# A two-layer transformer on eight cores: paddings, masks and first steps of the opening put in another order

### Which function is being tuned?

```
x = L0_attn_x                                   # (8, 512, 256), one row of 8 per core
x = x + L0_attn(layernorm(x), gamma, beta, w_qkv)        # causal mask: k <= q
x = x + L0_ffn(layernorm(x), w_gate, w_up, w_down)       # fp4 quantise: x, weights, h
x = x + L1_attn(layernorm(x), Wq, bq, ..., Wo, bo)       # allowed = (j <= i) & (i - j < 64)
x = x + L1_ffn(layernorm(x), w_gate, w_up, w_down)       # silu(x wg) * (x wu) @ wd, weights int / 127
```

### What was edited?

The memset of the second key padding (`kpad.0.1`) goes from VectorE to GpSimd and gets a semaphore of its own. `masks.2` moves behind the first weight split on GpSimd (`wt.0.0`), and `masks.3` behind layer 0's last quantisation (`hq.2.3.7`). VectorE takes both normalisations and both affine steps ahead of the splits of the weights; ScalarE takes the second weight copy and the two copies of x ahead of its query paddings. The fillers of the opening go from 11, 5, 8 to 10, 3, 12.

```diff
--- before.py
+++ after.py
@@ -129,7 +129,7 @@
 
 ORDERS = {
     "PE": """
-warm.11@0 tp.0.0@4 warm.5@0 tp.0.1@1 warm.8@0 qk.0.0@0 v.0@4 qk.0.1@2 warm.3@3 tp.1.1@7 tp.1.0@4 warm.5@3 max.0.0.0@1
+warm.10@0 tp.0.0@4 warm.3@0 tp.0.1@1 warm.12@0 qk.0.0@0 v.0@4 qk.0.1@2 warm.3@3 tp.1.1@7 tp.1.0@4 warm.5@3 max.0.0.0@1
 max.0.0.1@5 max.0.1.0@2 max.0.1.1@0 wt.0.0@3 wt.0.1@7 negmax.0.0@6 max.0.2.0@5 max.0.2.1@2 negmax.0.1@4 qk.1.0@1
 max.0.3.0@4 negmax.0.2@0 qk.1.1@5 exp.0.0.0@6 exp.0.0.1@2 max.0.3.1@0 wt.1.0@3 exp.0.1.0@6 max.1.0.0@3 max.1.0.1@1
 pv.0.0.0@5 pv.0.0.1 wt.1.1@6 exp.0.2.0@3 exp.0.1.1@7 max.1.0.2@5 max.1.0.3@0 out.0.0@4 pv.0.1.0@3 pv.0.1.1
@@ -155,7 +155,7 @@
 dc.4.3 dc.4.4 dc.4.5
 """,
     "ACT": """
-kpad.1.1 w0.0 qpad.1.0 w0.1 tp.0.0 tp.0.1 qpad.1.1 qk.0.0 kpad.1.0 wq.0.4 v.0 qk.0.1 tpa.1.1 tpa.1.0 tp.1.1 tp.1.0
+kpad.1.1 w0.0 w0.1 tp.0.0 tp.0.1 qpad.1.0 qpad.1.1 qk.0.0 kpad.1.0 wq.0.4 v.0 qk.0.1 tpa.1.1 tpa.1.0 tp.1.1 tp.1.0
 wt.0.0 wt.0.1 wload.2 negmax.0.0 wth.0.0 negmax.0.1 wq.1.4 qk.1.0 negmax.0.2 wth.0.1 qk.1.1 exp.0.0.0 exp.0.0.1 wt.1.0
 exp.0.1.0 wth.1.0 wq.2.4 pv.0.0.1 wt.1.1 wload.3 exp.0.2.0 exp.0.1.1 wth.1.1 bload.0 pv.0.1.1 negmax.0.3 exp.0.2.1
 wt.2.0 negmax.1.0 bload.1 wload.4 wth.2.0 wq.3.4 pv.0.2.1 wt.2.1 exp.0.3.0 wth.2.1 exp.0.3.1 bsplit.0 bsplit.1 v.1
@@ -172,8 +172,8 @@
 h1.4.2 c.4.4 h1.4.3 c.4.5 h1.4.4 h1.4.5
 """,
     "DVE": """
-kpad.0.1 kpad.0.0 st.0.0 ag.0.0 ln.0.0.0 st.0.1 ag.0.1 ln.0.1.0 ln.0.0.1 w0.0 ln.0.1.1 tp.0.0 tp.0.1 w0.1 tp.0.1
-tp.0.0 st.1.1 wq.0.0 ag.1.1 st.1.0 wq.0.1 ln.1.1.0 ag.1.0 wq.0.2 qk.0.0 vpad.0 ln.1.0.0 wq.1.0 ln.1.1.1 ln.1.0.1
+kpad.0.0 st.0.0 ag.0.0 ln.0.0.0 st.0.1 ag.0.1 ln.0.1.0 ln.0.0.1 ln.0.1.1 tp.0.0 tp.0.1 w0.0 w0.1 tp.0.0
+tp.0.1 st.1.1 wq.0.0 ag.1.1 st.1.0 wq.0.1 ln.1.1.0 ag.1.0 wq.0.2 qk.0.0 vpad.0 ln.1.0.0 wq.1.0 ln.1.1.1 ln.1.0.1
 wq.1.1 wq.0.5 qk.0.1 wq.1.2 wq.0.6 max.0.0.0 max.0.0.1 max.0.1.0 max.0.1.1 max.0.2.0 max.0.2.1 wq.1.5 qk.1.0 wq.1.6
 wq.2.0 max.0.3.0 wq.2.1 wq.2.2 max.0.3.1 qk.1.1 max.1.0.0 max.1.0.1 wq.2.5 wq.2.6 max.1.0.2 max.1.0.3 wq.3.0 rcp.0.0
 wq.3.1 rcp.0.1 wq.3.2 out.0.0 out.0.1 max.1.1.0 max.1.1.1 max.1.1.2 wq.3.5 rcp.0.2 wq.3.6 max.1.1.3 max.1.2.0 wz.4
@@ -197,12 +197,12 @@
 h1.4.2 c.4.4 h1.4.3 c.4.5 h1.4.4 h1.4.5 dc.4.5
 """,
     "Pool": """
-masks.0 qpad.0.0 masks.1 ln.0.0.0 ln.0.1.0 masks.2 qpad.0.1 ln.1.1.0 wq.0.3 ln.1.0.0 masks.3 wq.0.7 tp.1.0 tp.1.1
-wq.1.3 wt.0.0 wq.1.7 wt.0.1 wq.2.3 wt.1.0 wq.2.7 wt.1.1 wq.3.3 out.0.0 out.0.1 wt.2.0 wt.2.1 wq.3.7 bsplit.0 out.0.2
+masks.0 qpad.0.0 masks.1 ln.0.0.0 ln.0.1.0 kpad.0.1 qpad.0.1 ln.1.1.0 wq.0.3 ln.1.0.0 wq.0.7 tp.1.0 tp.1.1
+wq.1.3 wt.0.0 masks.2 wq.1.7 wt.0.1 wq.2.3 wt.1.0 wq.2.7 wt.1.1 wq.3.3 out.0.0 out.0.1 wt.2.0 wt.2.1 wq.3.7 bsplit.0 out.0.2
 wt.3.0 out.0.3 wq.4.3 bsplit.1 lnF.1.0.0 lnF.1.1.0 wq.4.7 xq.1.0.3 wt.3.1 xq.1.0.7 wq.5.3 wt.4.0 xq.1.1.3 ints.0
 wq.5.7 u.1.0 out.1.0 xq.1.1.7 u.1.1 hq.1.0.3 out.1.1 out.1.2 hq.1.1.3 out.1.3 wt.4.1 lnF.2.0.0 hq.1.0.7 hq.1.1.7 u.1.2
 xq.2.0.3 u.1.3 lnF.2.1.0 wt.5.0 xq.2.0.7 hq.1.2.3 hq.1.3.3 xq.2.1.3 hq.1.2.7 wt.5.1 hq.1.3.7 xq.2.1.7 u.2.0 u.2.1
-hq.2.0.3 ln.2.0.0 ln.2.1.0 hq.2.1.3 u.2.2 hq.2.0.7 u.2.3 hq.2.1.7 hq.2.2.3 hq.2.3.3 hq.2.2.7 hq.2.3.7 ln.3.0.0 bo.2
+hq.2.0.3 ln.2.0.0 ln.2.1.0 hq.2.1.3 u.2.2 hq.2.0.7 u.2.3 hq.2.1.7 hq.2.2.3 hq.2.3.3 hq.2.2.7 hq.2.3.7 masks.3 ln.3.0.0 bo.2
 ln.3.1.0 ints.1 bo.3 lnF.3.0.0 lnF.3.1.0 lnF.4.0.0 lnF.4.1.0
 """,
     "SP": """
@@ -284,6 +284,12 @@
     if step[0] == "c":
         return step[1] == FFN[-1]
     return (step[1], step[2]) >= (2, 0)
+
+
+def k_padding(i, c):
+
+
+    return "k_padded_later" if (i, c) == (0, 1) else f"k_padded{i % 2}"
 
 
 def increments(step):
@@ -342,7 +348,7 @@
         "store": {"stored": 16 * T},
         "masks": {"masks_ready": 1},
         "vpad": {"v_padded": 1},
-        "kpad": {f"k_padded{i % 2}": 1},
+        "kpad": {k_padding(i, step[2] if kind == "kpad" else 0): 1},
         "qpad": {f"q_padded{i % 2}": 1},
         "ints": {f"ints_in{i}": 16},
     }[kind]
@@ -357,7 +363,7 @@
     "DVE": ["v_biased", "g_ready", "h1_ready", "stats", "mean", "moments", "statsF", "meanF", "momentsF", "sums_in", "w_zeroed", "xh_ready", "xhF_ready", "xT_ready", "qk_ready", "max_done",
             "o_ready", "oT_split", "x_wo", "qx_max", "qx_floor", "qx1", "qx_sum", "qx3", "qh_max", "qh_floor", "qh1", "qh_sum",
             "qh3", "xTF_ready", "act_ready", "hT_ready", "x_ffn", "wq_max", "wq_floor", "wq1", "wq_sum", "wq3", "w0_lo", "k_padded0", "xT_aff", "xT_first", "v_padded"],
-    "Pool": ["q_padded0", "wt_lo", "h_ready", "rstd", "rstdF", "xT_split", "x_att", "xb_ready", "qx2", "xq_ready", "qh2", "hq_ready", "wq2",
+    "Pool": ["k_padded_later", "q_padded0", "wt_lo", "h_ready", "rstd", "rstdF", "xT_split", "x_att", "xb_ready", "qx2", "xq_ready", "qh2", "hq_ready", "wq2",
              "wq_ready", "b_lo", "masks_ready", "ints_in0",
              "ints_in1"],
 }
@@ -623,7 +629,7 @@
                     elif att(i)[0] == 1:
                         sp.wait_ge(*at("exp_scores", ("exp", 1, g, len(exp_jobs(1)) - 1)))
                     else:
-                        sp.wait_ge(*at(f"k_padded{i}", ("kpad", i, c)))
+                        sp.wait_ge(*at(k_padding(i, c), ("kpad", i, c)))
                         sp.wait_ge(*at(f"q_padded{i}", ("qpad", i, c)))
                     for n in (1, 2) if step in begun else (0,):
                         of_q, of_k = PASSES[n]
@@ -688,6 +694,8 @@
                         keep(band_k[:, first:first + n], off_q, 1, -1)
                         keep(band_k[:, first:first + n], WINDOW - 1 - off_q, -1, 1)
                     pool.drain().then_inc(sems["masks_ready"], 1)
+                elif kind == "kpad":
+                    pool.memset(k_rows[step[2]][:, :, 0:HS].bitcast(F32), 1.0).then_inc(sems["k_padded_later"], 1)
                 elif kind == "qpad":
                     pool.memset(q_rows[i][step[2]][:, :, :].bitcast(F32), 0.0).then_inc(sems["q_padded0"], 1)
                 elif kind == "tp":
```

### What does the profiler show before the change?

The page is one execution under the profiler, slowest core; times in us unless marked ns, Lnnn a source line. Parts: engine busy times, 40 slices in busy tenths (PEclk is TensorE's granted clock), DMA queues, the critical chain, the costliest instruction groups (busy, mean ns, idle before and its releaser), DMA issues.

```text
span 180.3 us, 4241 instructions; the slowest of 8 cores (178.4 to 180.3 us)
## 1 busy us (share of the span) xinstructions
PE 167.3 (93%) x1477; PEld 140.7 (78%) x1477; DVE 144.4 (80%) x326; ACT 110.8 (61%) x213; POOL 95.5 (53%) x136
## 2 busy tenths in 40 slices
PE   5878797999999999999799899999998999999992
PEld 1356686767876679786499799999897989898992
DVE  6998989798999978669999899996374674289782
ACT  5867644877888687977364553265633546654860
POOL 6679794657699757989997965063000011002000
PEclk9999999999999999999999999999999999999999
DMA  6813544574602000900001006607552000000011
GB/s 143 254 68 102 153 122 144 138 157 141 221 1 80 5 0 12 340 1 4 0 4 59 0 4 167 182 2 175 133 151 75 3 5 1 5 0 0 4 58 58
DMA packets 11860, 14.30 MB, mean 79 GB/s; under 512 B 1280, under 2 KB 10688, under 8 KB 11840
## 3 DMA queue, kind: packets, MB, share of 16 engines
q1 hardware_dynamic: 8960, 8.20, 16.4%
q10 hardware_dynamic: 1824, 3.48, 7.1%
q0 software_dynamic: 1056, 2.36, 4.4%
HBM read 7.15 MB, written 0.52 MB: 43 GB/s over the span
## 4 chain that ended last, share of the span: by engine, by line
PE 67%; DVE 10%; POOL 9%; DMA 5%; issue 4%; SPq 2%; ACT 1%; DVEq 0%; POOLq 0%; ACTq 0%
PE ps L923 8%; PE ps L1015 6%; PE ps L889 6%; PE ps L970 6%; DMA rows<-qk 5%; PE ps L850 5%; PE ps L898 4%; PE ps L858 3%; PE ps L853 3%; PE ps L894 3%; PE ps L1028 3%; PE ps L817 2%; POOL ln_rs L710 2%; PE ps L903 2%; PE ps L981 2%
## 5 line engine op out<-in xcount | busy, mean ns | idle before, releaser
L1335 DVE TENSOR_REDUCE negm<-ps 128x4 f32<-128x768 f32 (+4 forms) x40 | 39.5, 1001 | 6.6 <-PE ps L858 3.5
L1108 ACT ACTIVATE work<-ps 128x1024 f32<-128x1024 f32 (+3 forms) x40 | 32.3, 832 | 10.8 <-PE ps L898 6.8
L710 POOL TENSOR_TENSOR ln_rs<-ln_ve,neg_half 128x1 f32<-128x1 f32 x16 | 10.0, 625 | 45.9 <-DVE ln_ve L1221 45.6
L597 POOL TENSOR_TENSOR work<-work,q_neg 128x768 f32<-128x768 f32 (+4 forms) x18 | 17.8, 992 | 12.6 <-DVE work L594 11.5
L1038 ACT ACTIVATE work<-ps 128x256 f32<-128x256 f32 (+3 forms) x34 | 14.4, 435 | 10.2 <-PE ps L923 5.7
L587 POOL TENSOR_TENSOR work<-work,q_maxima 128x768 f32<-128x768 f32 (+4 forms) x18 | 17.8, 991 | 0.0
L850 PE MATMUL ps<-rows 127*128 127x128 f32 (+3 forms) x64 | 16.1, 362 | 1.7 <-DMA rows<-qk 1.7
L923 PE MATMUL ps<-work 128*32 128x256 f32 (+3 forms) x352 | 17.0, 321 | 0.0
L889 PE MATMUL ps<-rows 128*128 128x256 f32 (+1 forms) x96 | 15.9, 292 | 0.0
L781 PE MATMUL ps<-identb 128*128 128x512 bf16 x47 | 13.2, 431 | 2.2 <-POOLq L665 2.2
L591 DVE SCALAR_TENSOR_TENSOR work<-work 128x768 f32<-128x768 f32 (+4 forms) x18 | 13.1, 730 | 2.3 <-ACT work L1172 1.1
(11 more groups left out here) (153 smaller groups left out, 488.4 us busy)
## 6 DMA issues: line engine op xcount, KB each, us to landing
rows<-qk SPq DMA_DIRECT2D x48, 128.0 KB, 2.6
w_first<-in_w_gu POOLq DMA_DIRECT2D x1, 1536.0 KB, 8.2
work<-in_w_att ACTq DMA_DIRECT2D x2, 512.0 KB, 5.1
work<-in_w_qkv ACTq DMA_DIRECT2D x2, 384.0 KB, 5.3
work<-in_w_gu SPq DMA_DIRECT2D x2, 384.0 KB, 5.0
w_gu_h<-in_w_dn POOLq DMA_DIRECT2D x1, 768.0 KB, 6.1
work<-in_w_dn ACTq DMA_DIRECT2D x2, 352.0 KB, 4.5
work<-in_x SPq DMA_DIRECT2D x2, 256.0 KB, 4.1
```

Source lines behind the costliest of these rows:

```text
L597: return eng.tensor_tensor(blocks(dst), blocks(xn), per_block(q_neg[w], xn.shape[-1] // BLK), ALU.mult)
L710: pool.tensor_tensor(ln_rs[w][:, t:t + 1], ln_ve[w][:, t:t + 1], neg_half[:, :], ALU.pow)\
L1108: act.activation(dst, head_columns(s, n, heads)[:, :, skip:n], ACT.Exp, scale=HD ** -0.5)\
L1335: dve.tensor_reduce(dst, src, AX_X, ALU.max, negate=True).then_inc(sems["max_done"], 1)
```

### How long did it take before?

| | before |
|---|---|
| median of 3 runs | 182.48 us |
| profiled execution's own time | 182.12 us |
| its span, slowest of 8 cores | 180.3 us |
| busy: TensorE, VectorE, ScalarE, GpSimd | 93%, 80%, 61%, 53% |
| chain that ended last | TensorE 67%, VectorE 10%, GpSimd 9%, DMA 5% |
| memset of one key padding on VectorE (2048 columns) | 1.76 us |
| memset of one query padding on GpSimd (2048 columns) | 1.81 us |
| band_q: memset, then 7 selects on GpSimd | 0.57 us, 4.08 us |
| band_k: memset, then 6 selects on GpSimd | 0.41 us, 3.52 us |

### What did the forecast say?

The prediction took VectorE's order to bound the start and TensorE's order the rest from 28.84 us. An earlier projection and quantiser step, with moved masks costing little, summed to 0.5 us off 182.48: 182.0 us, range 180.8 to 183.2.

### Faster or slower?

Slower: a run takes 2.9% more time than it did.

The changed kernel takes 187.32 us (median of 5 runs, 186.58 to 187.94) against 182.13 us for the kernel before on the same chip: a ratio of 1.0286, interval 1.0247 to 1.0325. The forecast was 182.0 us. A few single executions were disturbed by a much lower clock on two or more cores of one die and are left out, so every time quoted here is the median of the undisturbed ones.

A forecast was written before the change was run, and what follows sets the result against it.

The forecast's parts named there:

- x's statistics start 1.3 us earlier with the memset gone: Opening, VectorE: removing the 1.76 us memset ahead of x's statistics frees the 1.3 us between load and statistics.
- About 0.9 us of it reaches the first transpose, and the first projection comes 0.3 to 0.5 us earlier: Opening: GpSimd's first masks leave about 0.9 us for the first transpose; small VectorE gaps leave the projection 0.3 to 0.5.
- GpSimd's first quantiser step comes about 1.3 us earlier, and the transfers of the rows pass on about half of that: Opening, GpSimd: 4.65 us of band_q leaves, 1.81 us of padding comes; SyncE's row transfers pass on about half a microsecond.
- The moved masks cost little: GpSimd: band_q meets 2.50 us of idle time at 30.21 us, band_k's 3.9 us having left just before.
- band_k falls into 5.61 us of idle time: GpSimd, behind layer 0's last quantisation: the moved band_k mask meets 5.61 us of idle time, so it costs little.
- ScalarE's two paddings end as the projection does: Opening, ScalarE: its two paddings end just as the first projection does.
- The strongest way to the other side: Near 33 us: band_q's 4.65 us holds the second weight piece, TensorE waits 1.5 us, total 183.5 us; no separate chance given.
- 0.5 us gained: Whole kernel: the sum of the terms, 0.5 us off 182.48 us, giving 182.0 us.

The follow-up runs named there:

- the run without the memset collision: The changed kernel with GpSimd's memset of the second key padding made to wait for VectorE's second normalisation; 184.08 us, ratio 1.0108 to the kernel before.

### Why was the prediction wrong?

**The main cause of the slowdown is the new place of the band_q mask on GpSimd, ahead of the last quantiser step of the second weight piece.** It makes TensorE wait 1.65 to 1.93 us for that piece on all eight cores. With the mask put back into the opening, the rest of the change untouched, the time falls from 187.32 us to 182.98; part of these 4.3 us belongs to the second cause, which struck fewer cores in that kernel. With GpSimd's paddings kept clear of VectorE, the mask's place alone leaves the kernel 2.1 us slower than before (184.1 against 182.0), and leaving out the mask's seven selects brings 2.9 us (181.2). The kernel before with only its masks moved takes 185.25 us; in that run the second normalisation of x also ended late, at 9.8 to 10.1 us instead of 8.7 to 9.3.

**The second cause is that GpSimd's memsets hold up one VectorE instruction.** The second normalisation of x, 0.41 us long by itself, now ended behind one of the two memsets (8.64 us) or both (10.39 us). Making the padding wait for it brought 187.3 us to 184.1, and with the mask back as well the kernel takes 182.16 us, ratio 0.9998 (0.9969 to 1.0027): no third cause is needed. With the mask back this second cause is worth only 0.8 us (182.98 - 182.16). Each cause alone thus costs 2.1 and 0.8 us, and both together 5.2 (187.3 - 182.1). The other 2.3 us are not split by any run. Two things on record bear on them: more cores were late when the mask was late as well, and in the changed kernel both losses could fall on one core. The slowest one of its profile had both falls of the clock and a span of 185.2 us; the four with the fall in the opening alone had 182.4 to 182.9. The Trainium skill, page "SBUF — State Buffer", section "Who interferes with whom", says that GpSimd shares VectorE's second pair of ports, that a VectorE instruction in a two-port mode (`tensor_scalar` can enter one) and a GpSimd instruction exclude each other for their whole length, and that a VectorE instruction with two SBUF inputs isn't held by a GpSimd one that only writes. The traces agree with it: where one query padding met the normalisation alone, it took 1.52 us instead of 0.41 and ended just behind the memset (9.81 and 9.67 us); on a core where the normalisation got through between the memsets, four affine steps that read PSUM ran in 1.42 us beside the second memset, and the two-input split of the weights started at 9.90 us, before that memset ended at 10.39. That the normalisation ran in a two-port mode is inferred, as no run here shows the mode.

Step by step:

- *x's statistics start 1.3 us earlier with the memset gone.* Right: 3.84 instead of 5.48 us, 0.4 us of it because x came sooner.
- *About 0.9 us of it reaches the first transpose, and the first projection comes 0.3 to 0.5 us earlier.* The first part nearly held: the transpose started at 6.80 us instead of 7.55. For the projection the forecast took the 1.76 us memset as gone from VectorE's way. It went to GpSimd, right beside the normalisation, and this step failed: the projection came 0.4 us later on three cores and 2.2 to 3.1 us later on five. With GpSimd's paddings made to wait for the normalisation, it came at 11.44 to 12.12 us, against 12.06 to 12.61 before: 0.6 us earlier on the middle core, slightly more than forecast.
- *GpSimd's first quantiser step comes about 1.3 us earlier, and the transfers of the rows pass on about half of that.* In the changed kernel the step came 0.4 us earlier on three cores (15.06 instead of 15.45 us) and 1.3 to 1.7 us later on five, behind the late normalisation. With the paddings made to wait it came 0.8 to 1.5 us earlier. The wait of 1.19 us for rows at 28.84 us, on which this term leaned, stood on one core of eight. What the transfers passed on wasn't measured by itself.
- *The moved masks cost little: band_q meets 2.50 us of idle time, and band_k has left the engine just before.* This failed, and the numbers were at hand: 4.65 us into 2.50 us leaves 2.15 us over. It was assumed that band_k's leaving would open the rest of the room. GpSimd does reach the mask sooner: 25.46 us in the run without the memset collision, where the same place came at 27.7 before. But what ends the idle stretch came sooner as well: VectorE releases the next quantiser step at 28.50 us (in the run without selects) instead of 30.21 us. The stretch as a whole moved and grew only to 3.1 us (0.58 + 2.52), so that behind the full mask the step starts at 30.38 us, 1.88 us late (the two starts are from two kernels), and TensorE waits 1.91 us. The forecast also judged by the one core whose TensorE reached the piece at 33.23 us; on the other seven it was there at 31.9 to 32.2 us.
- *The strongest way to the other side, a 1.5 us wait there and 183.5 us in all.* The right place and nearly the right wait (1.9 us), wrongly given as the unlikely case. With the collision taken away, this case alone measured 184.1 us, 0.6 us above its price. The wait was counted at its length and the clock behind it left out, which is the likely rest; no run isolates it.
- *band_k falls into 5.61 us of idle time.* Right: GpSimd has 2.45 us left there.
- *ScalarE's two paddings end as the projection does.* Right where the opening was on time (core 0 of the kernel whose paddings wait): they ended at 12.99 us, and the copy behind them began at 13.13. The projection itself had started at 11.44 us there.
- *0.5 us gained.* A gain of 0.8 us exists (181.2 against 182.0, ratio 0.9956, interval 0.9930 to 0.9982), but only with the mask's selects in neither place, which also spares GpSimd 4 us of work. In the opening they stand in the way of the second half's first step: its transpose starts at 17.59 to 17.93 us with them there, and at 16.73 to 17.33 without.

What the clock adds: it is at 0.50 (1.2 GHz) behind the wait of 2.55 us at 10 us, where 12 fillers then took 5.33 us, and behind the wait of 1.91 us at 35 us on some cores. The time is that of the slowest of eight cores, so a fall that strikes a few of them is mostly in it: in all five executions of the changed kernel the slowest core had a mean granted clock of 0.969 to 0.979. With the wait for the mask alone, the cores whose clock fell (0.83 over 30 to 40 us) had spans of 180.8 to 182.2 us, the others 178.9 to 180.8.

### What carries over to other kernels?

Before work is moved into an idle stretch of an engine, compare its length with the stretch and don't count on work removed upstream to widen it: when both its ends are set by other engines, an earlier start moves the stretch and hardly lengthens it. A memset that leaves VectorE for GpSimd isn't gone if it lands beside a VectorE instruction like the normalisation here (a `tensor_scalar` from SBUF to SBUF); look for what VectorE does in those microseconds, and place a large GpSimd memset beside reads of PSUM or two-input work. Price a new wait of TensorE with the clock behind it, on the worst core, not only at its own length.

### What did the runs show of the hardware that was not expected?

- VectorE's second normalisation didn't always get its turn between two back-to-back memsets: on five of eight cores of one run it waited for both, on three for one; with the mask behind the memsets one core of eight, with other fillers all eight. What decides who goes first at 8.5 us stays open and wasn't tried.
- The kernel before showed GpSimd held up as well: a select of band_q that takes 0.35 us by itself took 1.15 us (core 5, from 10.0 us) while VectorE's two-input split of the weights ran (10.04 to 10.99 us).
- The wait of 1.9 us for the second weight piece was followed by a fallen clock on two to five of eight cores, by the kernel, and not on the others of the same execution.
- The fillers' places mattered once the opening was late: with 5 ahead of a late transpose and 8 behind it the kernel took 185.7 us, with 3 and 12 it took 187.3 us. The two edits weren't tried apart.
- Shorter waits were followed by a fallen clock too: with the paddings made to wait and the mask put back, two of eight cores stood at 0.50 from 19 to 22 us, behind waits of TensorE of 1.1 and 0.83 us that ended at 17.6 and 18.9 us.
